# RWKV block with routed attention on one core: token norms on VectorE, attention steps gathered in the recurrence, last two attentions interleaved

## The chip, the cores and the metric

The kernel runs on one core of a Trainium2 chip. The metric is the device time of one execution in microseconds, the median of several runs. The engines are TensorE (PE, its weight loads PEld), VectorE (DVE), ScalarE (ACT), GpSimd (POOL) and SyncE (SP, which issues DMAs here). The kernel is written with one instruction stream for each engine, and semaphores between them.

## The reference, cut to what matters

The input x is 4 sequences (batches) of 1024 tokens of 256 channels, all float32. Three layers follow each other, each added to what it reads:

```python
h = x * softmax(tanh(x @ W1 + b1) @ W2 + b2)        # token pooling; weights over the 1024 tokens
u = layernorm(h)
u1 = u + (sigmoid(xr @ Wr) * wkv(k=xk @ Wk, v=xv @ Wv)) @ Wo      # RWKV; xk, xv, xr mix a token's norm with the one before it
u2 = u1 + sigmoid(xr2 @ Wr_ffn) * (relu(xk2 @ Wk_ffn)**2 @ Wv_ffn)  # FFN layer, 1024 hidden features
h = h + u2
g = sigmoid(layernorm(h) @ Wg); idx = top_k(g, 512)  # router
q, k, v = (layernorm(h)[idx] @ Wq, @ Wk, @ Wv)       # 16 heads of 16 channels
h[idx] += g[idx] * (softmax(q k^T / 4) v) @ Wo
```

`wkv` is a recurrence over the tokens, in each channel by itself, with a running maximum pp. It is computed with three scans (maximum, denominator, numerator) and products between them.

## The kernel before, in words

**Laps.** The program is a start, four laps and a tail. Lap i works on four batches at once: b = i has its recurrence, FFN layer and router; a = i-1 has the first part of its attention (the kept 512 tokens, their projections, the maxima of the scores of each query); c = i-2 has the second part (probabilities, values, output); n = i+1 has its pooling, norms and projections k, v, r, all ahead of its own recurrence. `LAPS` (L38) holds these tuples, and each engine's block has a function `iteration(b, a, c, n)` that writes its calls in order by hand. Nothing but that order and the semaphores decides when a thing runs: an engine takes its instructions one after the other, so whatever stands behind a waiting instruction waits too. In the tail, attention 3 runs from its kept tokens to its output.

**Names in the rows.** k, v, r of a batch lie in KB, MB/VR and VR, channels in partitions and 1024 tokens along the row (in two halves of 128 channels, d = 0 and 1). The recurrence is `wkv(b, d, steps)` on VectorE (L1284): steps 0 to 5 make the exponents, ScalarE takes four exponentials of a half (`wkv_exp`, L949), step 7 is the product V of step 5's result and v, steps 8 and 9 are the scans (XN<-EB and XN<-EB,V), 10 to 15 products and sums, then ScalarE makes the quotient by a logarithm and an exponential (`wkv_quotient`, L955), and steps 16 and 17 end in KB. Its `output` on TensorE (L577, rows PA<-WO,KB) is added to XA, the tokens' residual stream (token in partition, 256 channels along the row, eight tiles); then come second norm, mix, and the FFN layer (`hidden`, rows PA<-MA,WKF; `hidden_products`, PA<-WVF,VR). The last part of a lap is the router: `router_logits`, `gates`, and `rank` (L1450 and following), where VectorE compares each token's gate with all others (ABOVE, EQUAL) and TensorE counts (`rank_counts`, L548). GpSimd scatters the tokens that are kept to DRAM (kept_d) by their rank.

**Attention** goes by 16 steps of key tokens (four groups of four heads, four blocks of 128 keys). A step is two pairs of score products (`key_scores`, L686, rows PC<-QS,KS), two exponentials on ScalarE (`exps`, L1049, 128x1024 each), and the products with the values (`values`, L699, rows PO<-PR/AT/SEL,VV), which bring the sums along. `attend` (L745) writes the scores of a step ahead of the values of the one before. The probabilities go round four places, two in PR, one in AT, one in SEL (`SLOTS`, L192), so attention c holds these buffers until its last value. After it, `sums` turns the sums (PC<-IDN,OT), VectorE inverts and spreads them (`inverse_sums`, L1487, PR<-RSUM), TensorE turns them back, VectorE multiplies (`normalise`, OT<-OT,PC), and `head_output` (L734, PC<-WO,OT) gives the output, which GpSimd's scatter-add puts onto the result in DRAM. The first part of attention is `kept` (turns the kept rows), `query_key`, `own_values`, `stack` (lays heads out at partitions), and 32 `query_scores` (PC<-KS,QS), each followed by a maximum on VectorE (NM<-PC), with `maxima_rows` after 16 and 32.

**Places in PSUM.** PA is a ring of three banks, PC one of two pairs of banks, PO one bank for the values. A place of a ring is claimed by TensorE when the one that used it last has been emptied:

```python
banks = Ring([PA[:, i, :] for i in range(3)], s_pa, bank_emptied)
pairs = Ring([PC[:, i, :, :] for i in range(2)], s_pc, pair_emptied)
```

**Order around the change.** In lap i TensorE first takes steps 8 to 15 of attention c, sums, kept tokens of a, inverse sums, head output, values and first projection of a, and only then `output(b)`. Steps 0 to 7 were taken in the ranking of the lap before, one ahead of each two count groups and the last four behind. VectorE has the recurrence alone in its order but for `inverse_sums` ahead of step 7 of half 1 and `normalise` behind its step 9. ScalarE writes all tiles with a token's own scale and shift (`apply_norm`, `pooled`, `norm_tokens`, `residual`, `norm2_tokens`, `router_tokens`: eight tiles of 128x256 each per batch). In the last ranking all of steps 0 to 15 of attention 2 and its output are taken (`finish`, L751) before the tail begins.

## Time and profile before

| | |
|---|---|
| median of 3 runs | 1068.25 us (1067.52 to 1068.31) |
| the profiled execution: its own time | 1068.82 us |
| its span | 1067.0 us |
| granted TensorE clock, mean over the span | 0.837 |
| PE busy (weight loads apart) | 810.5 us, 76% (438.4) |
| DVE busy | 585.1 us, 55% |
| ACT busy | 527.1 us, 49% |
| POOL busy | 111.2 us, 10% |
| chain that ended last | PE 51%, DVE 20%, ACT 17%, issue 10%, POOL 1%, DMA 1% |

The span is what the profiler saw of the engines' work; the execution's own time is a little above it. Busy time is the time in which an engine had an instruction under way, so a share of 76% says nothing of where the other 24% lie. The chain is the list of work that, followed back from the last instruction, set the end: at each step to what released it. "issue" is time in which the engine waited for nothing that the profile shows. The granted clock is the share of full speed that TensorE was given in a stretch: 1.0 is 2.4 GHz, 0.5 is 1.2 GHz, and a number between them a mix.

### The profile page before, as it was taken

Reading aid. Unit: us, or ns where it says so; the run is one execution under the profiler, and the core shown is the slowest. Engines: PE = TensorE matmul, PEld = TensorE weight load, DVE = VectorE, ACT = ScalarE, POOL = GpSimd, SP = SyncE. Lnnn points to the kernel's source line nnn. Section 1 sums busy time; section 2 is a strip of 40 time slices with the busy share of each in tenths; the row PEclk is TensorE's granted clock in tenths of the full one; section 3 lists DMA queues with packets and bytes.
Section 4 is the critical chain, followed back from the end, with each engine's and each line's share of the span. In section 5 each row is a group of like instructions: output and inputs, shape, how many; then the busy total and the mean of one; then the engine's idle time right before and its main releaser. Section 6 shows DMA issues by size and latency. Waiting matters only on the chain.

```text
span 1067.0 us, 9524 instructions
## 1 busy us (share of the span) xinstructions
PE 810.5 (76%) x3428; PEld 438.4 (41%) x3428; DVE 585.1 (55%) x934; ACT 527.1 (49%) x735; POOL 111.2 (10%) x103
## 2 busy tenths in 40 slices
PE   3640699880599878956899888956799896887785
PEld 2310465630446535411655636411655563252223
DVE  1459614479855557572665576573665765017511
ACT  3344376343476262667265353678265335832381
POOL 0100001015000010130300010040200001220002
PEclk8685699895789889965889989975889997995588
DMA  7000000011000000100100000000100000110001
GB/s 281 0 0 1 0 1 20 1 59 40 1 1 1 22 1 22 41 21 20 20 0 1 3 21 22 2 21 0 34 7 1 22 1 25 39 20 1 3 3 20
DMA packets 19805, 21.24 MB, mean 20 GB/s; under 512 B 4269, under 2 KB 17319, under 8 KB 19504
## 3 DMA queue, kind: packets, MB, share of 16 engines
q1 hardware_dynamic: 15920, 16.42, 4.8%
q0 software_dynamic: 3840, 4.22, 2.3%
q8 instruction: 28, 0.46, 0.2%
q14 instruction: 17, 0.14, 0.0%
HBM read 11.96 MB, written 10.78 MB: 21 GB/s over the span
## 4 chain that ended last, share of the span: by engine, by line
PE 51%; DVE 20%; ACT 17%; issue 10%; POOL 1%; DMA 1%; SPq 0%; DVEq 0%; ACTq 0%; POOLq 0%
PE PA L607 9%; PE PA L573 7%; PE PA L619 7%; DVE NM L1479 4%; PE PO L710 3%; PE PC L741 3%; PE PA L597 3%; PE PA L584 3%; PE PC L675 3%; PE PC L640 2%; PE PC L695 2%; ACT PR L1055 2%; PE PC L664 2%; ACT KB L884 2%; ACT SEL L1055 1%
## 5 line engine op out<-in xcount | busy, mean ns | idle before, releaser
L1479 DVE TENSOR_REDUCE NM<-PC 128x2 f32<-128x1024 f32 x128 | 151.4, 1217 | 101.9 <-PE PC L675 101.8
L607 PE MATMUL PA<-MA,WKF 128*128 128x512 f32 x256 | 138.8, 678 | 0.5 <-ACT V L1000 0.5
L619 PE MATMUL PA<-WVF,VR 128*128 128x256 f32 x512 | 119.7, 389 | 5.2 <-ACT VR L1002 5.2
L619 PEld LDWEIGHTS PA<-WVF,VR 128*128 128x128 f32 x512 | 97.5, 194 | 27.1 <-issue 7.0
L695 PE MATMUL PC<-QS,KS 64*128 64x512 f32 x256 | 69.8, 576 | 47.7 <-ACT PR L1055 34.2
L675 PE MATMUL PC<-KS,QS 64*128 64x512 f32 x256 | 68.0, 557 | 24.3 <-DVE NM L1479 20.2
L695 PEld LDWEIGHTS PC<-QS,KS 64*128 64x128 f32 x256 | 27.1, 218 | 119.4 <-ACT PR L1055 68.8
L607 PEld LDWEIGHTS PA<-MA,WKF 128*128 128x128 f32 x256 | 49.4, 210 | 59.7 <-issue 55.5
L422 POOL TENSOR_TENSOR RS<-VE,HALF 128x4 f32<-128x4 f32 x16 | 16.2, 1014 | 545.3 <-DVE VE L1425 394.4
L1055 ACT ACTIVATE PR<-PC 128x1024 f32<-128x1024 f32 x64 | 62.4, 1029 | 19.6 <-PE PC L695 19.6
L1000 ACT ACTIVATE V<-PA 128x512 f32<-128x512 f32 x64 | 37.9, 592 | 62.9 <-PE PA L607 62.8
L584 PE MATMUL PA<-WO,KB 128*128 128x256 f32 x128 | 31.7, 407 | 47.7 <-DVE KB L1359 47.7
L675 PEld LDWEIGHTS PC<-KS,QS 64*128 64x128 f32 x256 | 25.7, 211 | 83.4 <-DVE NM L1479 50.5
L418 POOL TENSOR_TENSOR HOLD<-HALF 128x1 f32<-128x1 f32 x25 | 17.5, 699 | 341.5 <-ACT MA L1071 247.7
L1491 DVE RECIPROCAL RSUM<-PC 128x32 f32<-128x32 f32 x8 | 2.9, 357 | 88.5 <-PE PC L721 88.5
L584 PEld LDWEIGHTS PA<-WO,KB 128*128 128x128 f32 x128 | 25.9, 205 | 54.7 <-issue 29.9
L710 PE MATMUL PO<-PR,VV 128*32 128x512 f32 x256 | 43.6, 760 | 0.6
L436 POOL DMA_INDIRECT kept_d<-KBT,RANK x32 | 42.9, 1340 | 9.0 <-issue 9.0
L741 PE MATMUL PC<-WO,OT 128*128 128x256 f32 x128 | 33.9, 431 | 11.8 <-DVE OT L1502 11.8
L710 PE MATMUL PO<-AT,VV 128*32 128x512 f32 x128 | 41.2, 729 | 1.2 <-ACT SEL L1055 1.2
L1002 ACT ACTIVATE VR<-V 128x512 f32<-128x512 f32 x64 | 40.3, 630 | 2.0
L710 PE MATMUL PO<-SEL,VV 128*32 128x512 f32 x128 | 41.2, 729 | 0.0
(175 smaller groups left out, 1429.4 us busy)
## 6 DMA issues: line engine op xcount, KB each, us to landing
HXS<-in_x SPq DMA_DIRECT2D x4, 1024.0 KB, 5.5
out_tokens<-XA SPq DMA_DIRECT2D x8, 512.0 KB, 2.9
SEL<-kept_d SPq DMA_DIRECT2D x4, 512.0 KB, 3.6
WKF<-in_w_kf SPq DMA_DIRECT2D x1, 1024.0 KB, 7.4
...
```

What stands on the lines that cost most here:

```text
L436: pool.indirect_dma_start(out=kept_d, out_offset=bass.IndirectOffsetOnAxis(ap=RANK[:, t:t + 1], axis=0), in_=KBT[:, t, :], in_offset=None, ...
L573: m = pe.matmul(dst, w[:, c, P * d:P * d + P], src[:, c, TQ * q:TQ * q + TQ], start=c == 0, stop=c == CH - 1)
L584: m = pe.matmul(dst[:, C * j:C * j + C], KB[:, d, P * t:P * t + P], WO[:, d, :], start=d == 0, stop=d == CH - 1)
L607: m = pe.matmul(dst, WKF[:, c, P * block:P * block + P], MA[:, c, TQ * q:TQ * q + TQ], start=c == 0, stop=c == CH - 1)
L619: m = pe.matmul(dst[:, C * j:C * j + C], HID[:, f, P * t:P * t + P], WVF[:, f, :], start=f == 0, stop=f == NF - 1)
L675: m = pe.matmul(dst[:, r, :], QS[64 * r:64 * r + 64, j, P * t:P * t + P], KS[64 * r:64 * r + 64, j, :], start=True, stop=True)
L695: m = pe.matmul(dst[:, i, :], KS[64 * i:64 * i + 64, j, P * t:P * t + P], QS[64 * i:64 * i + 64, j, :], start=True, stop=True)
L710: m = pe.matmul(PO[32 * i:32 * i + 32, :], VV[:, t, 4 * g + i, :], probs[:, i % 2, :], start=t == 0, stop=t == KT - 1, tile_position=(0, 3 ...
L741: m = pe.matmul(dst[:, 0, C * i:C * i + C], OT[:, g, P * t:P * t + P], WO2[:, g, :], start=g == 0, stop=g == NG - 1)
L1002: act.activation(HID[:, f % NF, :], tmp, ACT.Square).then_inc(s_hid[0], 1)
L1055: act.activation(SLOTS[(2 * step + n) % 4], src, ACT.Exp, scale=0.25).then_inc(s_p[0], 1)
L1479: dve.tensor_reduce(NM[:, t, 2 * j:2 * j + 2], src, AX.X, ALU.max, negate=True).then_inc(s_nm[0], 1)
```

## The change

Four things are done together; the work itself, its sizes and its types stay.

1. **Token tiles on VectorE.** The tiles that ScalarE wrote with scale and shift of a token (`pooled`, `norm_tokens`, the residual, the second norm, the router's tokens) are now written by VectorE with a tensor_scalar, each right behind the shift that it needs.
2. **Attention steps gathered.** Of attention c, the ranking now takes steps 0 and 1 instead of 0 to 7, and the next lap's recurrence takes 2 to 15 instead of 8 to 15. The counts go to PO instead of a bank of PA; r's projections of batch n stand between counts. ScalarE takes the first four exponentials of lap 0's recurrence between r's copies.
3. **Output first.** `output(b)` now stands directly behind step 15's scores; last values, sums, kept tokens, own values and both projections come behind it, between second norm and FFN layer, and inverse sums and head output between the first hidden features. The spread sums go to EE and PP instead of PR, attention's output to EE instead of MA.
4. **Last two attentions interleaved.** Attention 2's steps 2 to 15 are taken in the tail with the first part of attention 3 between them. So that both find room, attentions 2 and 3 have their probabilities in VR, the FFN layer's buffer of hidden features (`LATE`), and attention 3's rows of maxima lie in EB.

Besides, GpSimd takes the second norm ahead of the scatter-add; SyncE's load of the kept gates is a call of its own, which comes last in the tail; energies stand ahead of `maxima_rows`; one table load of ScalarE by hand stands ahead of `norm` instead of at the lap's start.

The diff, cut to its core:

```diff
-        SLOTS = [PR[:, 0, :, :], PR[:, 1, :, :], AT[:, :, :],
+        EARLY = [PR[:, 0, :, :], PR[:, 1, :, :], AT[:, :, :],
                  SEL[:, :, :].rearrange("p t c -> p (t c)").rearrange("p (i n) -> p i n", n=CAP)]
+        LATE = [VR[:, i, c, :].rearrange("p (i n) -> p i n", n=CAP) for i in range(2) for c in range(CH)]
+        SLOTS = [EARLY, EARLY, LATE, LATE]
...
+        RWIDE = [wide.rearrange("p (g t w) -> p g t w", g=2, t=KT) for wide in GT]
...
@@ GpSimd, iteration @@
+                second_norm(b, 0)
+                second_norm(b, 1)
                 if c is not None:
                     scatter_add(c)
-                second_norm(b, 0)
-                second_norm(b, 1)
...
@@ SyncE, after the laps @@
-            kept(B - 1, B - 2)
+            kept_rows(B - 1, None)
             max_rows(B - 1, 0)
             max_rows(B - 1, 1)
+            kept_gates(B - 1, B - 2)
...
@@ TensorE, iteration @@
                 if c is not None:
-                    attend(c, range(8, 16))
+                    attend(c, range(2, 16))
+                output(b)
+                if c is not None:
                     values(c, NG * KT - 1)
                     sums(c)
                 if a is not None:
                     kept(a)
-                if c is not None:
-                    inverse_sums(c)
-                    head_output(c)
+                norm2(b, 0)
                 if a is not None:
                     own_values(a, 0)
                     own_values(a, 1)
                     query_key(a, 0)
-                output(b)
+                norm2(b, 1)
                 if a is not None:
                     query_key(a, 1)
+                hidden(b, 0)
+                if c is not None:
+                    inverse_sums(c)
...
+                if c is not None:
+                    head_output(c)
+                hidden(b, 2)
...
+                rank_clear(b)
+                for i in range(NT // 2):
+                    if n is not None and i < 2:
+                        project(n, "r", range(i, i + 1))
+                    if a is not None and i >= 2:
+                        key_scores(a, i - 2)
+                    rank_counts(b, 2 * i)
+                    rank_counts(b, 2 * i + 1)
+                if a is not None:
+                    values(a, 0)
+                if n is not None:
+                    project(n, "r", range(2, 4))
+            def tail(c, a):
+                attend(c, range(2, 10))
                 kept(a)
+                attend(c, (10,))
                 query_key(a, 0)
+                attend(c, (11,))
                 query_key(a, 1)
+                attend(c, (12,))
+                for i in range(3):
+                    stack(a, i)
+                    query_scores(a, 2 * i)
+                    query_scores(a, 2 * i + 1)
+                    attend(c, (13 + i,))
+                values(c, NG * KT - 1)
+                some_scores(a, 6, 8)
+                stack(a, 3)
+                sums(c)
...
@@ ScalarE, iteration @@
-                act.preload_act_table_set("natural_log_exp_and_others")
-                for i in range(4):
-                    wkv_exp(b, 0, i)
+                some_exps(c, (2,))
+                if b:
+                    for i in range(4):
+                        wkv_exp(b, 0, i)
                 r_exp(b, 0)
-                some_exps(c, (8, 9))
+                some_exps(c, range(3, 8))
                 wkv_quotient(b, 0, 0)
-                some_exps(c, (10,))
+                some_exps(c, (8,))
                 wkv_exp(b, 1, 0)
                 wkv_exp(b, 1, 1)
                 wkv_quotient(b, 0, 1)
-                some_exps(c, (11,))
+                some_exps(c, (9,))
                 wkv_exp(b, 1, 2)
                 wkv_exp(b, 1, 3)
                 r_exp(b, 1)
-                some_exps(c, (12,))
-                residual(b, 0)
-                some_exps(c, (13,))
-                residual(b, 1)
+                some_exps(c, range(10, 14))
+                wkv_quotient(b, 1, 0)
+                wkv_quotient(b, 1, 1)
                 some_exps(c, (14, 15))
...
@@ VectorE @@
+            def apply_norm(tiles, dst, src, scale, shift, done):
+                for t in tiles:
+                    dve.tensor_scalar(dst[:, t, :], src[:, t, :], scale[:, t:t + 1], shift[:, t:t + 1],
+                                      ALU.mult, ALU.add).then_inc(done[0], 1)
...
+            def residual(b):
+
+                eng.wait_ge(s_sh[0], upto(b, s_sh, 2))
+                eng.wait_ge(s_out[0], upto(b, s_out, 0))
+                apply_norm(range(NT), XA, hx(b), RSX[:, b % 2, 0:NT], SHR[:, b % 2, :], s_xa)
...
-                wkv(b, 0, range(16))
+                wkv(b, 0, range(6))
+                residual(b)
+                wkv(b, 0, range(7, 16))
                 wkv(b, 1, range(4))
                 wkv(b, 0, (16,))
                 wkv(b, 0, (17,))
                 wkv(b, 1, (4, 5))
-                if c is not None:
-                    inverse_sums(c)
-                wkv(b, 1, (7, 8, 9))
-                if c is not None:
-                    normalise(c)
-                wkv(b, 1, range(10, 18))
+                wkv(b, 1, range(7, 18))
```

**TensorE, end of lap 2's recurrence.** Before, from the last values of attention 0 (PO) to the second projection of attention 1's keys (AT,WK); `output` is PA<-WO,KB:

```order
L710 MATMUL PO<-PR,VV 32x512 x4
L710 MATMUL PO<-AT,VV 32x512 x2
L710 MATMUL PO<-SEL,VV 32x512 x2
L721 MATMUL PC<-IDN,OT 128x128 x16
L631 MATMUL PC<-IDN,SEL 128x128 x8
L730 MATMUL PC<-IDN,PR 128x128 x16
L741 MATMUL PC<-WO,OT 128x256 x16
L650 MATMUL PA<-WV,AT 128x256 x8
L640 MATMUL PC<-AT,WQ 128x512 x4
L584 MATMUL PA<-WO,KB 128x256 x16
L640 MATMUL PC<-AT,WK 128x512 x4
```

After, from step 15's scores on:

```order
L703 MATMUL PC<-QS,KS 128x512 x4
L720 MATMUL PO<-PR,VV 32x512 x4
L592 MATMUL PA<-WO,KB 128x256 x16
L720 MATMUL PO<-AT,VV 32x512 x2
L720 MATMUL PO<-SEL,VV 32x512 x2
L731 MATMUL PC<-IDN,OT 128x128 x16
L639 MATMUL PC<-IDN,SEL 128x128 x8
L514 MATMUL PA<-IDN,VR 128x128 x8
L658 MATMUL PA<-WV,AT 128x256 x8
L648 MATMUL PC<-AT,WQ 128x512 x4
L514 MATMUL PA<-IDN,VR 128x128 x8
L648 MATMUL PC<-AT,WK 128x512 x4
```

The output moved from behind the sums, the kept rows' turning, the head output, the values and one projection to a place ahead of all of them.

**VectorE, half 1 of the recurrence of lap 2.** Before (PR<-RSUM spreads the inverted sums, OT<-OT,PC normalises):

```order
L1315 SCALAR_TENSOR_TENSOR EB<-PP,DECN 128x1024
L1318 TENSOR_TENSOR EB<-KB,PP 128x1024
L1491 RECIPROCAL RSUM<-PC 128x32 x2
L1495 COPY PR<-RSUM 128x1024 x2
L1322 TENSOR_TENSOR V<-EB,VR 128x1024
L1328 SCALAR_TENSOR_TENSOR XN<-EB 128x1024
L1331 SCALAR_TENSOR_TENSOR XN<-EB,V 128x1024
L1502 TENSOR_TENSOR OT<-OT,PC 128x1024 x2
L1337 TENSOR_TENSOR EB<-MB,XN 128x1024
```

After, the same steps of the recurrence:

```order
L1323 SCALAR_TENSOR_TENSOR EB<-PP,DECN 128x1024
L1326 TENSOR_TENSOR EB<-KB,PP 128x1024
L1330 TENSOR_TENSOR V<-EB,VR 128x1024
L1336 SCALAR_TENSOR_TENSOR XN<-EB 128x1024
L1339 SCALAR_TENSOR_TENSOR XN<-EB,V 128x1024
L1345 TENSOR_TENSOR EB<-MB,XN 128x1024
```

Inverting, spreading and normalising left the recurrence; they now stand behind the second norm's statistics (here the spreading, now to EE and PP) and behind the mix:

```order
L1208 BN_AGGR MV<-STATS 128x2 x4
L1381 TENSOR_SCALAR VE<-MV 128x4
L1504 RECIPROCAL RSUM<-PC 128x32 x2
L1508 COPY EE<-RSUM 128x1024
L1508 COPY PP<-RSUM 128x1024
L1217 SCALAR_TENSOR_TENSOR SH<-MV,RS 128x4
L1212 TENSOR_SCALAR VR<-XA,RS,SH 128x256 x4
L1395 TENSOR_TENSOR EB<-XN 128x512 x2
```

**TensorE, tail.** Before, the first part of attention 3 began only behind attention 2's head output (PC<-WO,OT):

```order
L721 MATMUL PC<-IDN,OT 128x128 x16
L730 MATMUL PC<-IDN,PR 128x128 x16
L741 MATMUL PC<-WO,OT 128x256 x16
L631 MATMUL PC<-IDN,SEL 128x128 x8
L640 MATMUL PC<-AT,WQ 128x512 x4
L640 MATMUL PC<-AT,WK 128x512 x4
L650 MATMUL PA<-WV,AT 128x256 x8
L664 MATMUL PC<-QHL,STK 128x512 x4
L664 MATMUL PC<-KHL,STK 128x512 x4
```

After, from the turning of attention 3's kept rows on, steps of attention 2 (PC<-QS,KS and PO<-VR,VV) stand between its pieces:

```order
L639 MATMUL PC<-IDN,SEL 128x128 x8
L703 MATMUL PC<-QS,KS 128x512 x4
L720 MATMUL PO<-VR,VV 32x512 x4
L648 MATMUL PC<-AT,WQ 128x512 x4
L703 MATMUL PC<-QS,KS 128x512 x4
L720 MATMUL PO<-VR,VV 32x512 x4
L648 MATMUL PC<-AT,WK 128x512 x4
L703 MATMUL PC<-QS,KS 128x512 x4
L720 MATMUL PO<-VR,VV 32x512 x4
L672 MATMUL PC<-QHL,STK 128x512 x4
L672 MATMUL PC<-KHL,STK 128x512 x4
L683 MATMUL PC<-KS,QS 128x512 x4
```

Attention 3's kept rows, projections and first scores moved ahead of attention 2's last six steps; all of them but the values claim pairs of PC.

## Rows read from the trace of the kernel before

**Rows 1.** Stretches: length, busy us (instructions) of PE, PEld, DVE, ACT, POOL; granted clock, DMA.

```profile
236.91:287.53 50.62, 11.77 (x34) 8.06 (x35) 44.41 (x36) 23.08 (x28) 17.32 (x10) 0.56 0.07 21
287.53:315.10 27.57, 26.24 (x98) 14.93 (x98) 16.91 (x40) 17.61 (x26) 2.05 (x2) 0.88 0.00 0
432.11:448.77 16.66, 15.84 (x133) 7.19 (x131) 8.65 (x25) 10.53 (x13) 0.00 (x0) 1.00 0.00 1
448.77:531.66 82.89, 56.38 (x248) 25.34 (x247) 48.30 (x42) 49.27 (x60) 20.50 (x18) 0.71 0.09 18
531.66:561.74 30.08, 28.39 (x103) 15.57 (x101) 16.82 (x40) 18.64 (x26) 2.05 (x2) 0.83 0.05 5
675.84:802.66 126.82, 97.79 (x479) 47.26 (x477) 73.81 (x106) 78.44 (x99) 22.57 (x20) 0.80 0.07 13
904.18:984.10 79.92, 65.35 (x320) 30.56 (x320) 25.11 (x25) 38.54 (x46) 15.45 (x18) 0.86 0.11 21
```

**Rows 2.** Timeline of VectorE, lap 3: start, us, instruction, idle before it and releaser.

```profile
706.39 1.22 DVE L1322 TENSOR_TENSOR V<-EB,VR 128x1024 f32<-128x1024 f32 x1 [6.51 <-ACT EB L953]
...
747.76 0.36 DVE L1491 RECIPROCAL RSUM<-PC 128x32 f32<-128x32 f32 x1 [17.89 <-PE PC L721]
...
769.52 1.22 DVE L1356 SCALAR_TENSOR_TENSOR EB<-VR,EB 128x1024 f32<-128x1024 f32 x1 [4.69 <-ACT EB L959]
772.73 1.23 DVE L1359 TENSOR_TENSOR KB<-V,EB 128x1024 f32<-128x1024 f32 x1 [1.99 <-ACT EB L962]
```

**Rows 3.** Timeline of ScalarE: first exponentials of lap 3's recurrence.

```profile
702.40 2.00 ACT L953 ACTIVATE MB<-MB 128x1024 f32<-128x1024 f32 x2
```

**Rows 4.** Page, part 5: attention's exponentials, busy us and mean ns of one.

```profile
L1055 ACT ACTIVATE PR<-PC 128x1024 f32<-128x1024 f32 x64 | 62.4, 1029 | 19.6 <-PE PC L695 19.6
```

**Rows 5.** Timeline of TensorE, attention steps at either clock, lap 3.

```profile
692.31 0.74 PE L695 MATMUL PC<-QS,KS 64*128 64x512 f32 x4
...
695.43 1.06 PE L710 MATMUL PO<-PR,VV 128*32 128x512 f32 x8
...
709.29 1.71 PE L695 MATMUL PC<-QS,KS 64*128 64x512 f32 x4 [6.65 <-ACT PR L1055]
710.93 1.93 PE L710 MATMUL PO<-PR,VV 128*32 128x512 f32 x8
```

**Rows 6.** Timeline of ScalarE, lap 3: four of the eight tiles of XA.

```profile
735.18 2.07 ACT L884 ACTIVATE XA<-HXS,SHR,RSX 128x256 f32<-128x256 f32 x4
```

**Rows 7.** Timeline of VectorE, lap 3: narrow compares of the ranking.

```profile
894.51 0.35 DVE L1457 TENSOR_SCALAR ABOVE<-EE,GC 128x256 bf16<-128x256 f32 x1
894.77 0.61 DVE L1460 TENSOR_SCALAR ABOVE<-EE,GC 128x768 bf16<-128x768 f32 x1
```

**Rows 8.** Timeline of ScalarE, lap 0: last copy of r, first exponentials.

```profile
64.88 0.60 ACT L929 ACTIVATE VR<-PA 128x512 f32<-128x512 f32 x1 [1.12 <-PE PA L573]
...
67.31 2.00 ACT L953 ACTIVATE MB<-MB 128x1024 f32<-128x1024 f32 x2
```

**Rows 9.** Timeline of VectorE, lap 0: first scan after those exponentials; wait in the ranking.

```profile
72.46 2.28 DVE L1328 TENSOR_TENSOR_SCAN XN<-EB 128x1024 f32<-128x1024 f32 x1
...
232.34 0.55 DVE L1457 TENSOR_SCALAR ABOVE<-EE,GC 128x640 bf16<-128x640 f32 x1 [3.45 <-PE PA L555]
```

**Rows 10.** Timeline of TensorE: stalls in the FFN stretches of laps 0 and 2.

```profile
194.06 7.01 PE L619 MATMUL PA<-WVF,VR 128*128 128x256 f32 x18 [3.59 <-ACT VR L1002]
...
610.29 1.95 PE L531 MATMUL PC<-W,MB 128*128 128x1 f32 x16 [2.59 <-DVE NM L1479]
...
626.25 0.57 PE L675 MATMUL PC<-KS,QS 64*128 64x512 f32 x2 [4.89 <-DVE NM L1479]
```

**Rows 11.** Timeline of TensorE, lap 3: head output, values and the first projection.

```profile
758.04 9.62 PE L741 MATMUL PC<-WO,OT 128*128 128x256 f32 x32 [4.22 <-DVE OT L1502]
767.50 3.62 PE L650 MATMUL PA<-WV,AT 128*128 128x256 f32 x16
```

**Rows 12.** Timeline of VectorE, tail: the first sixteen maxima.

```profile
965.70 18.33 DVE L1479 TENSOR_REDUCE NM<-PC 128x2 f32<-128x1024 f32 x16 [10.21 <-PE PC L675]
```

326 lines of the change are left out of this document (157 added, 169 removed).

## The prediction, as it was put on record

> **What bounds the kernel now.** I read the busy shares first, then the chain of waits, then stretch by stretch. No engine is full over the span, and the chain passes from TensorE to VectorE and ScalarE and back, so the program must be read in laps. A lap has a ranking, a recurrence, a change-over (from the first output matmul to the first query score) and an FFN stretch. In the stretches [rows 1] the reader is to see that lap 2's recurrence takes 82.89 us although VectorE, which carries it, works 48.30 of them; lap 1's, with no old attention beside it, takes 50.62. The timeline of VectorE in lap 3, whose recurrence is like lap 2's, says where the rest goes [rows 2]: 17.89 us behind the sums of the old attention, which stand ahead of its product V in its own queue, 6.51 for exponentials, 4.69 and 1.99 for the quotient on ScalarE, which is held by the old attention's output. The 6.51 come from ScalarE's order: sixteen attention exponentials, then a table load, then the recurrence's first at 702.40 [rows 3]. In the FFN stretches TensorE works nearly all the time, and what it loses are single stalls [rows 10].
>
> **The change, step by step.** All walks use durations of the profiled execution, 1068.8 us by its own time for a span of 1067.0; the median of the runs is 1068.25, so the sum is taken off either alike.
>
> *Lap 0, start.* ScalarE copied the last part of r at 64.88 and only then began four exponentials (two pairs of 2.00) [rows 8]; the scan they feed began at 72.46 [rows 9]. Now the exponentials stand between the copies, and the scan waits for the last copy alone, since it overwrites what r's matmuls read. That copy comes 0.7 us later than before, because pooling and statistics now follow each other on VectorE, where they overlapped across two engines, while the norm tiles take less. Scan at 66.2: **-6.2**.
>
> *Norms on VectorE.* ScalarE needs 2.07 us for four tiles [rows 6]. For a VectorE instruction of 128x256 with per-partition scalars the trace has a compare: 0.35 us, the next starting 0.26 later [rows 7]. I take 0.26, with bounds of 0.15 and 0.6, half a ScalarE tile's pace and a little above it: eight tiles take 2.1 us. The Trainium skill (VectorE: DVE Perf Modes, The TRN2 errata) prices such an instruction at 58 cycles and half the columns; that would be an estimated 0.19 us, 0.5 us less for eight tiles, and the sum would be some 2 us lower; the compare's measured pace decides here.
>
> *FFN stretches.* ScalarE no longer holds TensorE while it writes norm tiles: lap 0 gets back its stall of 3.59 [rows 10], 0.5 of another and 0.8 at its change-over, **-4.9**. In laps 1 to 3 the energies and scores no longer wait until the first half of the maxima is turned into rows: 2.59 [rows 10] goes. The 4.89 came from statistics that waited for ScalarE's pooling; VectorE now has 6.4 us more of its own there, so only part goes: VectorE is the next to be late. With the lower clock after each stall I get -5.5, -3 and -2.6, **-11.1**. Router tiles on VectorE delay the gates by 0.4 in laps 1 and 2, **+0.8**.
>
> *Ranking and residual.* In lap 0 VectorE waited 3.45 us for counts queued behind r's matmuls [rows 9]; now r's parts stand between counts: **-3.4**. The residual's 2.1 us stand on VectorE where it had 1.2 us of idle in lap 1: **+1.0**.
>
> *Lap 1's change-over.* It took 27.57 us with TensorE busy 26.24 [rows 1]. The turning of the kept rows, their values (3.62 [rows 11]) and one projection, 7.9 us together, were hidden in the recurrence and now come after the output. The output starts at the lower clock, 2.3 more, since nothing runs before it; 1.8 of gaps fill up: **+8.4**.
>
> *Laps 2 and 3, from the first compare of the ranking to the first score.* Before: 16.66 + 82.89 + 30.08 = 129.6, and 126.8 in lap 3 [rows 1]. Three parts make the time after.
> (a) Ranking: its own work is 8.65 [rows 1], and six of eight attention steps leave it. 9.1.
> (b) Recurrence with fourteen steps. VectorE's own work is 48.3, less 5.5 for sums and normalising, which leave, and 2.1 for the residual: 44.9. Waits that stay: 2 before V; 1 for the logarithm, as five steps stand ahead of it; 3 for the second half's exponentials, behind steps 8 and 9; 3 at the quotient behind steps 10 to 13; the quotient's own two exponentials, 3; and step 14's pair and values ahead of the output on TensorE, 1.5. 13.5, so 58.4. A step needs 2.06 us of ScalarE (two of 1.029 [rows 4]), while TensorE needs 0.74 + 1.06 at the high clock and 1.71 + 1.93 at the low one [rows 5]; I let each burst begin low.
> (c) Change-over: TensorE's 28.39 of before, and what moved behind the output: head output (9.62 at a clock that rose under way [rows 11], 7.1 at the high level), values 3.6, a projection 3.4, sums, their inverse and the kept rows' turning 5, last values 1.1: 20.2. The old slow parts, 3, fall away; waits for the kept rows' transfer and two others add 3. 48.5. Sums and normalising on VectorE, and the attention's output on ScalarE, run beside these.
> Sum 116.0: **-13.6** and **-10.8**.
>
> *Queues moved.* GpSimd now takes the second norm before the scatter-add (four scatters ahead of it before); the adds end some 15 us before the gate of the FFN needs EE. SyncE's load of the kept gates waits for them, the maxima's transfer behind it has 50 us to spare. In the tail this load goes last. Each costs nothing; without that cover it would cost the adds' 8 us.
>
> *Tail.* From the end of the last ranking to the sixteenth maximum: 79.92 us, TensorE busy 65.35 [rows 1], the maxima themselves 18.33 for sixteen [rows 12]. Now attention 2 and the start of attention 3 are interleaved, but all of it goes through the two pairs of PC, each claimed only when the one two back is emptied. A walk: steps 2 to 9, 16 us; kept rows, projections, steps 10 to 12, 18; stacking and steps 13 to 15 with six maxima, 20; the rest, 28. 82: overlap gives nothing, as each stage hands the pair to another engine. **+2**, bounds -14 (only the engines' work counts) and +12 (low clock).
>
> *Clock.* I walked (c) at the high clock, yet the change-overs were granted 0.83 and 0.88 [rows 1]: +2 in each of three, **+6**.
>
> Sum: -6.2 -4.9 -11.1 +0.8 -3.4 +1.0 +8.4 -13.6 -10.8 +2 +6 = **-31.8**, 1068.25 - 31.8 = **1036.5**.
>
> **Rivals.**
> *The recurrence is bound by TensorE at the low clock.* For it: lap 2's recurrence had 0.71 granted, idle between bursts. Fourteen steps of 3.64 are 51 us beside idle before each burst; +9 in laps 2 and 3, +8 in the tail: 1062. Against: bursts of five and four steps are long enough that I expect the clock back. 0.12.
> *The tail overlaps after all* and the fuller queue keeps the clock up: -14 - 6, 1017. For it: TensorE's 65 us of 80 leave room. 0.18.
> *Slower.* Place: the change-overs of laps 1 to 3, now 31 + 43 + 43 us of matmuls that nothing hides, with short waits on PC and PA between them. At the low clock each such us costs another. From a third of this work at the low level on (39 us) the gain is gone; at half of it, +59 - 38 gives 1089. For it: the recurrence hands them a low clock. The Trainium skill (TensorE: Matmul & The Clock Gate, A second HAM failure mode) describes matmuls that cycle through PSUM banks with short idles, whose clock swings between its levels; by that rule this rival's time would come out. The trace agrees that the clock swings (0.56 to 1.00 [rows 1]). Against: change-overs were granted 0.83 and more with gaps of their own. 0.08.
> That the change does not do what it says (the waits merely move to the quotient) is the first rival's case at its worst.
>
> **How the numbers follow.** Forecast 0.62, rivals 0.12, 0.18, 0.08. Its own parts err by 5 or so each; the range 1012 to 1063 takes in the first two rivals. A measurement tells 0.2%, 2 us, from no change. All but the slower rival and a badly missed first one are faster: 0.89, 0.03 the same, 0.08 slower.
>
> **What would show it.** Right: no wait of VectorE for sums inside the recurrence; lap 2's ranking near 9 us, recurrence 58, change-over 48 with clock above 0.8; lap 1's change-over near 36; sixteenth maximum of the tail 82 us after the ranking. Wrong: recurrences over 67 with clock 0.5 throughout; change-overs over 60; a tail of 66.

## The result, and the profile after

The changed kernel takes **1058.18 us** by the median of four runs (1052.46 to 1058.51), the kernel before 1068.28; the ratio is 0.9894, with an interval of 0.986 to 0.9928. It is faster by 1.1%, 10 us, where 31.8 were forecast, and lies inside the stated range (1012 to 1063) but far from its middle. The profiled execution took 1058.45 us, its span 1056.4.

The page of the changed kernel: busy time of the engines, the granted clock in tenths by 40 slices of the span, the chain by engine.

```profile
PE 804.9 (76%) x3428; PEld 436.5 (41%) x3428; DVE 632.6 (60%) x1098; ACT 455.1 (43%) x575; POOL 108.0 (10%) x103
...
PEclk9685699975699999877999999888989978758599
...
PE 48%; DVE 27%; ACT 12%; issue 9%; DMA 1%; POOL 1%; SPq 0%; DVEq 0%; POOLq 0%; ACTq 0%
```

VectorE has 47 us more than before, ScalarE 72 less: the tiles that moved. The chain gives VectorE 27% of the span instead of 20%. The clock's slices stand at 9 (90% or more) in lap 2's change-over and at 8 and 9 in the FFN stretches, and go down to 7 and 5 in the tail.

Stretches of the changed kernel, columns as in [rows 1]: lap 1's recurrence and change-over; lap 2's ranking, recurrence, change-over and hidden features 8 to 15; lap 3's change-over; from the last ranking to the turning of attention 3's first sixteen maxima, and a part of that.

```profile
224.30:276.80 52.50, 7.29 (x10) 2.69 (x10) 47.06 (x44) 17.22 (x18) 14.60 (x10) 0.53 0.07 20
276.80:328.70 51.90, 48.80 (x167) 26.08 (x167) 27.89 (x56) 23.57 (x32) 2.05 (x2) 0.90 0.00 1
426.60:435.60 9.00, 8.33 (x91) 4.49 (x89) 8.41 (x24) 5.17 (x7) 0.00 (x0) 0.92 0.00 0
435.60:491.20 55.60, 37.73 (x174) 10.45 (x174) 46.90 (x44) 42.80 (x48) 13.40 (x10) 0.75 0.03 10
491.20:557.60 66.40, 59.28 (x253) 34.85 (x253) 31.98 (x62) 28.55 (x40) 9.24 (x10) 0.97 0.10 16
593.20:620.30 27.10, 20.91 (x51) 7.56 (x51) 26.26 (x79) 9.27 (x16) 3.94 (x2) 0.94 0.07 22
720.70:792.30 71.60, 64.58 (x252) 38.34 (x250) 32.10 (x62) 28.57 (x40) 9.22 (x10) 0.88 0.10 15
...
876.30:974.19 97.89, 79.45 (x353) 35.79 (x353) 25.58 (x25) 43.79 (x50) 15.27 (x18) 0.78 0.07 15
914.90:944.90 30.00, 24.06 (x94) 8.15 (x89) 8.35 (x8) 14.40 (x15) 0.00 (x0) 0.54 0.00 1
```

Read against [rows 1], the ranking of lap 2 went from 16.66 to 9.00 us and its recurrence from 82.89 to 55.60, near what was walked (9.1 and 58.4); what it had hidden now stands in the change-over, with TensorE busy 59.28 of 66.40 us. The last two rows are new: 97.89 us from the last ranking to the turned maxima, and inside it 30 us in which TensorE was busy 24.06 and was granted 0.54.

All stretches, from the timelines of both profiled executions. A change-over is taken here from the recurrence's end (VectorE's last product KB<-V,EB) to the first matmul of the FFN's gates, since the change put a stacking behind the first score. The end is ScalarE's last instruction; 8.8 us follow it in the changed kernel and 8.9 in the one before. The column "forecast" has the prediction's terms, its clock term divided over the three change-overs.

| stretch | before, us | after, us | forecast | measured |
|---|---|---|---|---|
| start to end of lap 0's recurrence | 113.2 | 107.9 | -6.2 | -5.2 |
| lap 0, change-over and FFN | 111.4 | 107.7 | -4.9 | -3.7 |
| lap 0, ranking | 12.2 | 8.7 | -3.4 | -3.5 |
| lap 1, recurrence | 50.7 | 52.5 | +1.0 | +1.9 |
| lap 1, change-over | 40.3 | 51.9 | +10.4 | +11.6 |
| laps 2 and 3, ranking with recurrence | 99.1, 98.1 | 64.6, 63.5 | -62.6 | -69.1 |
| lap 2, change-over | 43.1 | 66.4 | +20.4 | +23.3 |
| lap 3, change-over | 41.3 | 71.6 | +21.8 | +30.3 |
| laps 1 to 3, from the gates to the next ranking | 104.5, 101.5, 78.1 | 98.1, 99.7, 75.0 | -10.3 | -11.3 |
| last ranking to the end | 164.6 | 180.1 | +2 | +15.5 |
| sum | | | -31.8 | -10.2 |

VectorE in lap 3, the rows that answer to [rows 2]: product V of either half, the quotient's two steps (start, us, instruction, idle before it and releaser).

```profile
678.85 1.23 DVE L1330 TENSOR_TENSOR V<-EB,VR 128x1024 f32<-128x1024 f32 x1 [2.87 <-ACT EB L950]
...
698.65 1.23 DVE L1367 TENSOR_TENSOR KB<-V,EB 128x1024 f32<-128x1024 f32 x1 [1.28 <-ACT EB L959]
...
703.53 1.23 DVE L1330 TENSOR_TENSOR V<-EB,VR 128x1024 f32<-128x1024 f32 x1 [1.19 <-ACT EB L950]
...
717.18 1.22 DVE L1364 SCALAR_TENSOR_TENSOR EB<-VR,EB 128x1024 f32<-128x1024 f32 x1 [1.12 <-ACT EB L956]
719.52 1.22 DVE L1367 TENSOR_TENSOR KB<-V,EB 128x1024 f32<-128x1024 f32 x1 [1.12 <-ACT EB L959]
```

The 17.89 us behind the sums are gone, V waits 2.87 and 1.19, the quotient 1.1 to 1.3 a time where it waits.

Eight token tiles of 128x256 on VectorE, by line and form (busy us, mean ns of one, idle before): the first norm, with scale and shift, and the pooling, with a scale alone.

```profile
L1212 DVE TENSOR_SCALAR KB<-HXS,SCR,SHN 128x256 f32<-128x256 f32 x32 | 10.7, 409 | 0.0
...
L1241 DVE TENSOR_SCALAR HXS<-HXS,PW 128x256 f32<-128x256 f32 x32 | 9.0, 344 | 0.0
```

TensorE in hidden features 8 to 15 of lap 2: the stalls there now.

```profile
601.69 0.50 PE L683 MATMUL PC<-KS,QS 64*128 64x512 f32 x2 [1.47 <-DVE NM L1489]
...
610.27 0.50 PE L683 MATMUL PC<-KS,QS 64*128 64x512 f32 x2 [2.34 <-DVE NM L1489]
...
618.04 0.49 PE L683 MATMUL PC<-KS,QS 64*128 64x512 f32 x2 [1.00 <-DVE NM L1489]
```

Three waits for maxima, 4.8 us, and three shorter ones of 1.4 us together stand where [rows 10] had one of 4.89 in this half (its 2.59 lay just ahead of hidden feature 8). The window 593.20:620.30 above suggests why: VectorE is busy 26.26 of 27.10 us. The experiments on the token tiles test it.

### The profile page after: what moved, and what is told of

Its sections match the earlier page's. It is cut to its first block, busy times and chain, and to the rows that moved or that the text cites. A ratio compares the mean times of both kernels' runs of the same rounds, so it can differ in the third digit from the quotient of the medians.

```text
span 1056.4 us, 9531 instructions
## 1 busy us (share of the span) xinstructions
PE 804.9 (76%) x3428; PEld 436.5 (41%) x3428; DVE 632.6 (60%) x1098; ACT 455.1 (43%) x575; POOL 108.0 (10%) x103
## 4 chain that ended last, share of the span: by engine, by line
PE 48%; DVE 27%; ACT 12%; issue 9%; DMA 1%; POOL 1%; SPq 0%; DVEq 0%; POOLq 0%; ACTq 0%
PE PA L615 8%; PE PA L627 7%; PE PA L581 6%; DVE NM L1489 5%; PE PO L720 4%; PE PA L592 3%; PE PA L605 3%; PE PC L683 3%; PE PC L751 2%; PE PC L648 2%; PE PC L703 2%; DVE XN L1339 2%; ACT VR L1044 2%; DVE STATS L1204 2%; PE PC L531 2%
## 5 line engine op out<-in xcount | busy, mean ns | idle before, releaser
L615 PE MATMUL PA<-MA,WKF 128*128 128x512 f32 x256 | 132.1, 650 | 0.6 <-DVE MA L1407 0.6
L627 PE MATMUL PA<-WVF,VR 128*128 128x256 f32 x512 | 117.2, 385 | 0.0
L592 PE MATMUL PA<-WO,KB 128*128 128x256 f32 x128 | 37.0, 456 | 85.6 <-DVE KB L1367 85.6
L1044 ACT ACTIVATE VR<-PC 128x1024 f32<-128x1024 f32 x64 | 62.2, 1032 | 40.5 <-PE PC L703 39.8
L703 PEld LDWEIGHTS PC<-QS,KS 64*128 64x128 f32 x256 | 27.3, 223 | 122.3 <-ACT PR L1044 39.7
L615 PEld LDWEIGHTS PA<-MA,WKF 128*128 128x128 f32 x256 | 47.7, 201 | 55.5 <-issue 50.7
L592 PEld LDWEIGHTS PA<-WO,KB 128*128 128x128 f32 x128 | 29.1, 233 | 96.8 <-issue 51.3
L683 PEld LDWEIGHTS PC<-KS,QS 64*128 64x128 f32 x256 | 24.8, 204 | 90.3 <-DVE NM L1489 39.9
L905 ACT ACTIVATE XN<-PA,VEC 128x512 f32<-128x512 f32 x32 | 23.6, 777 | 49.6 <-PE PA L514 49.3
L720 PE MATMUL PO<-VR,VV 128*32 128x512 f32 x256 | 42.5, 746 | 1.2 <-ACT VR L1044 0.6
L998 ACT ACTIVATE VR<-V 128x512 f32<-128x512 f32 x64 | 40.3, 630 | 2.0
L933 ACT ACTIVATE VR<-PA 128x512 f32<-128x512 f32 x32 | 19.1, 597 | 49.1 <-PE PA L581 49.1
L581 PE MATMUL PA<-MB,WK 128*128 128x512 f32 x64 | 31.5, 644 | 6.3 <-DVE MB L1221 4.5
L581 PE MATMUL PA<-XN,WR 128*128 128x512 f32 x64 | 34.9, 689 | 0.0
```

Source lines behind the costliest of these rows:

```text
L581: m = pe.matmul(dst, w[:, c, P * d:P * d + P], src[:, c, TQ * q:TQ * q + TQ], start=c == 0, stop=c == CH - 1)
L592: m = pe.matmul(dst[:, C * j:C * j + C], KB[:, d, P * t:P * t + P], WO[:, d, :], start=d == 0, stop=d == CH - 1)
L615: m = pe.matmul(dst, WKF[:, c, P * block:P * block + P], MA[:, c, TQ * q:TQ * q + TQ], start=c == 0, stop=c == CH - 1)
L627: m = pe.matmul(dst[:, C * j:C * j + C], HID[:, f, P * t:P * t + P], WVF[:, f, :], start=f == 0, stop=f == NF - 1)
L683: m = pe.matmul(dst[:, r, :], QS[64 * r:64 * r + 64, j, P * t:P * t + P], KS[64 * r:64 * r + 64, j, :], start=True, stop=True)
L703: m = pe.matmul(dst[:, i, :], KS[64 * i:64 * i + 64, j, P * t:P * t + P], QS[64 * i:64 * i + 64, j, :], start=True, stop=True)
```

## The experiments

All ratios are to the kernel before, run on the same chip. The changed kernel was run once more as their base. Timelines of the same instructions agree within 0.1 us from run to run in most stretches; what varies is where the clock falls. Lap 3's change-over is such a place: 71.6 us in the changed kernel and in two runs with another tail, but 69.2 and 68.8 in two more whose instructions are the same up to there.

Of the tail the expectations count to the sixteenth maximum and give 94.3 us for the changed kernel. That was read off grouped rows and is too short; here the tail is counted to the turning of these maxima, whose row is exact (97.9 us). This stretch varies too. In ten profiled executions that have the changed kernel's last ranking and tail, instruction for instruction, it took 92.9, 93.3, 93.8, 95.1, 95.2, 97.9 (three times), 98.4 and 98.6 us. So a difference from 97.9 us is certain only to about 5 us.

> The changed kernel itself, on the chip of the three runs beside it, as their base. Both theories: 1052 to 1059 us, 0.989 of before; first clock levels of the tail as in its profile (0.54 from the attention 2 steps between the stackings on).

Measured: 1057.07 us, ratio 0.9892 (0.987 to 0.9913); 97.9 us from the last ranking to the turned maxima, as in the first profile.

### The tail

```diff
-                attend(c, range(2, 10))
+                attend(c, range(2, 16))
+                values(c, NG * KT - 1)
+                sums(c)
+                inverse_sums(c)
+                head_output(c)
                 kept(a)
-                attend(c, (10,))
                 query_key(a, 0)
-                attend(c, (11,))
...
```

> Only the tail undone: attention 2 runs to its output before the first part of attention 3 begins, all else as changed. Theory 1 (the interleaving itself costs: short pieces that pass through the two pairs of PC lower the clock and hand a pair from engine to engine): the sixteenth maximum comes 81 to 83 us after the last ranking instead of 94.3, clock 0.9 or more until the projections; whole kernel 11 to 14 us faster than the changed one, about 1044. Theory 2 (what the tail lost is only the cover of the last ranking, which now holds two steps instead of three to four): sequential order gives the same time within 3 us. Theory 3 (the interleaving does hide work and something else is slow): 4 us or more slower.

Measured: 1047.87 us, ratio 0.98 (0.9779 to 0.982), 9.2 us faster than the changed kernel beside it. To the turned maxima, and the fourteen steps alone:

```profile
876.09:963.11 87.02, 72.72 (x352) 32.23 (x353) 25.10 (x25) 43.07 (x50) 15.46 (x18) 0.83 0.10 19
876.09:906.00 29.91, 27.93 (x168) 7.55 (x168) 0.17 (x1) 26.32 (x30) 8.33 (x10) 0.92 0.12 36
```

87.0 us instead of 97.9: theory 1 holds, and the kernel gained less than expected. Against the spread of the changed tail the gain is 6 to 12 us. The burst is granted 0.92, the whole 0.83. The sequential tail has its low stretch as well, later:

```profile
935.00:963.00 28.00, 20.38 (x67) 7.93 (x65) 18.28 (x16) 8.85 (x9) 0.00 (x0) 0.57 0.00 1
```

But there, from about 948 on, a score follows the one before it every 1.13 us, and TensorE waits 0.34 us before each for VectorE's maximum, so a low clock costs little.

> The tail in another order: attention 2's steps 2 to 15 in one burst, then its sums, inverse and head output between projections, stackings and scores of attention 3. Theory 1: burst at the full clock (14 steps in 29 us), then the sixteen maxima bound by VectorE (19.5 us) with the head output beside them; sixteenth maximum 74 to 78 us after the ranking, whole kernel 16 to 20 us faster than the changed one. Theory 2: at most 5 us faster. Theory 3: slower than the changed one.

```diff
+                attend(c, range(2, 16))
+                values(c, NG * KT - 1)
                 kept(a)
...
+                sums(c)
                 query_key(a, 0)
...
+                inverse_sums(c)
+                some_scores(a, 2, 4)
...
                 head_output(c)
...
+                some_scores(a, 10, 16)
```

Measured: 1045.61 us, ratio 0.9788 (0.977 to 0.9806), but 86.7 us to the turned maxima: the overlap of attention 2's end, which I had priced at 7 us, gives 0.3 there. My expectation missed.

> The changed tail, but attention 2's steps in three bursts (2 to 9, 10 to 12, 13 to 15) instead of one by one between projections and stackings. Open: whether the tail's 9.3 us lie in the one-by-one steps themselves (each pair of PC handed on between ScalarE and VectorE, at a clock of 0.54) or in attention 3's work coming between attention 2's at all. First: most of it comes back, sixteenth maximum 84 to 88 us after the last ranking instead of 94.3, kernel 6 to 9 us faster than the changed one. Second: within 2 us of the changed one.

```diff
-                attend(c, (10,))
+                attend(c, range(10, 13))
                 query_key(a, 0)
-                attend(c, (11,))
                 query_key(a, 1)
-                attend(c, (12,))
+                attend(c, range(13, 16))
...
-                    attend(c, (13 + i,))
```

Measured: 1043.53 us, ratio 0.9773 (0.9744 to 0.9801). 89.0 us instead of 97.9, with attention 3's kept rows and projections still between attention 2's steps, and its stackings and scores behind them:

```profile
871.25:960.27 89.02, 73.76 (x352) 34.46 (x353) 25.75 (x25) 43.35 (x50) 15.29 (x18) 0.84 0.08 17
```

Against the spread of the changed tail this is 4 to 10 us. So it is not attention 3's work between the steps as such that costs, but single steps between projections, stackings and scores. Whether the single step or its turn with the maxima is the worse, this run doesn't separate. One round of the changed tail on TensorE, from one step's values to the next one's, and the turning of the maxima:

```profile
923.42 1.93 PE L720 MATMUL PO<-VR,VV 128*32 128x512 f32 x8
925.28 1.22 PE L672 MATMUL PC<-QHL,STK 32*128 32x512 f32 x4
926.31 1.05 PE L672 MATMUL PC<-KHL,STK 32*128 32x512 f32 x4
927.62 0.79 PE L683 MATMUL PC<-KS,QS 64*128 64x512 f32 x2 [0.27 <-ACT QS L1027]
928.63 0.80 PE L683 MATMUL PC<-KS,QS 64*128 64x512 f32 x2 [0.21 <-ACT KS L1029]
929.74 0.80 PE L703 MATMUL PC<-QS,KS 64*128 64x512 f32 x2 [0.32 <-DVE NM L1489]
930.88 0.80 PE L703 MATMUL PC<-QS,KS 64*128 64x512 f32 x2 [0.34 <-DVE NM L1489]
931.60 1.93 PE L720 MATMUL PO<-VR,VV 128*32 128x512 f32 x8
...
974.19 1.01 PE L691 MATMUL PA<-IDN,NM 128*8 128x128 f32 x4 [1.86 <-DVE NM L1489]
```

A round of values, two stackings, two scores and a step's two pairs takes 8.18 us (923.42 to 931.60), of which its seven entries are busy some 7.4, all at the low clock: values 1.93 where [rows 5] have 1.06. TensorE is nearly full and yet slow. In the other executions of the same tail the same 30 us were granted 0.54 to 0.66. The Trainium skill (TensorE: Matmul & The Clock Gate, A second HAM failure mode) describes a clock that swings when matmuls cycle through PSUM banks with short idles; the trace agrees in so far as this stretch of short groups with idles of 0.2 to 0.3 us was granted 0.54. But the burst goes round the same two pairs, with idles of 0.2 to 0.4 us before many of its scores, and was granted 0.92, so going round the pairs does not by itself bring the low clock.

> On the kernel with the sequential tail: the last ranking as before too, counts in a bank of PA, steps 0 to 3 of attention 2 between counts, 4 to 7 behind. Theory 2 (the 6 us that the sequential tail still lacks against before are the steps that left the last ranking): the time from the last ranking's start to the end falls from 170.8 us to 164 to 166, whole kernel 5 to 6 us faster than with the sequential tail, about 1042. Rival (they are clock and the busy buffer): within 1.5 us of it.

```diff
+                dst = banks.claim(eng, b, "rank") if b == B - 1 else PO
...
+                    if n is None:
+                        attend(a, (i,))
...
+                if n is None:
+                    attend(a, range(4, 8))
```

Measured: 1042.13 us, ratio 0.9756 (0.9723 to 0.979), 5.7 us below the sequential tail; the two intervals overlap. From the last ranking's start to the end 165.5 us, from its end to the turned maxima 80.0, as before:

```profile
876.95:956.96 80.01, 66.04 (x321) 30.78 (x321) 25.08 (x25) 38.86 (x46) 15.47 (x18) 0.85 0.10 20
```

From the last ranking's start to the end the sequential tail had taken 170.8 us, so the steps that had left the ranking cost 5.3 us net: 7.0 behind it, less what they take in it. The tail's loss has these two parts, then: 97.9 to 87.0 by the order of the steps (6 to 12 us by the spread above), 87.0 to 80.0 by the steps that had left the last ranking.

### The token tiles

> Of the token tiles, those of the FFN stretches (pooling, first norm, router) go back to ScalarE in laps 0 to 3, in the order of before; energies stay ahead of the turning of the maxima. Theory V (VectorE bounds the second half of the hidden features, 26.3 us busy of 27.1 in lap 2): the three or four stalls behind maxima there go, the wait of about 4.9 us for pooled tokens returns; the FFN stretches of laps 1 to 3 together 1 to 6 us shorter. Rival C (the stalls come from TensorE's order of scores and stackings): no change within 1 us in laps 1 to 3, and lap 0 3 us longer in either case.

```diff
@@ VectorE @@
-                apply_norm(range(lo, hi), KBT[:, :, 0:C], XA, RS3, SH3, s_ti)
...
-                    pooled(n, range(4))
...
-                    norm_tokens(n)
...
@@ ScalarE @@
+                    pooled(n)
+                for f in range(10, 13):
+                    hidden(b, f)
+                router_tokens(b, 0)
...
+                    norm_tokens(n)
```

Measured: 1044.24 us, ratio 0.9772 (0.9752 to 0.9791), 12.8 us faster than the changed kernel. Hidden features 8 to 15 of laps 1 and 2 take 21.9 and 23.2 us instead of 27.3 and 27.3, and lap 2's read:

```profile
587.46:610.71 23.25, 20.44 (x53) 7.51 (x52) 20.18 (x60) 14.20 (x28) 3.94 (x2) 0.93 0.08 26
```

VectorE is busy 20.18 of 23.25. Of the wait for pooled tokens 2.34 us came back, not 4.9; why is not shown. Theory V holds, with more than was expected: the stretches from the gates to the next ranking got 5.7 and 6.0 us shorter in laps 1 and 2 and 0.9 longer in lap 3, 10.8 in all for 1 to 6. The rest lies where the edit does not reach: 4.1 us less in the tail (93.8 us to the turned maxima instead of 97.9, by the same instructions), 1.6 less in lap 1's change-over, 3.1 more in lap 2's. The expectation of the combined kernel below speaks of 5 us behind the 32nd maximum, from the same grouped rows; by exact rows the two kernels are alike there.

> Of the token tiles of the FFN stretches, the first norm's and the router's go back to ScalarE, pooling stays on VectorE. Theory V (VectorE bounds the hidden features 8 to 15): it gets back the 4.1 us a lap of these tiles there, but not the 2.2 us of pooling, and ScalarE has less to do than with all three: 9 to 14 us faster than the changed kernel, hidden 8 to 15 in 22 to 24 us in laps 1 and 2 instead of 27.3. Rival P (the run with all three gained by pooling on ScalarE, next to the energies, which starts the statistics in one piece): at most 5 us faster than the changed kernel.

Measured: 1047.3 us (1042.86 to 1047.62), ratio 0.979 (0.9758 to 0.9823): hidden 8 to 15 in 24.8 and 23.3 us, the first a little over the forecast of 22 to 24. The kernel is 9.8 us faster than the changed one by the median: theory V. The pooling's own share is within the spread.

> The eight VectorE tiles of the first norm of the next batch are written a second time, ahead of the real ones, to a free buffer (laps 0, 1, 2). One block of eight takes 2.7 us in the profile. Theory V: nearly all of it shows in laps 1 and 2, where VectorE bounds the hidden features 8 to 15, and in lap 0 nothing or little: 4 to 6 us slower than the changed kernel, more if the clock falls. Rival C (VectorE has room behind the maxima, 37 us idle for lap 2's scores): 1 us slower at most.

```diff
+                    for t in range(NT):
+                        dve.tensor_scalar(MB[:, t // 4, C * (t % 4):C * (t % 4) + C], HXS[:, n % 2, t, :], PW[:, t:t + 1], PW[:, t:t + 1],
+                                          ALU.mult, ALU.add)
                     norm_tokens(n)
```

Measured: 1062.38 us (1054.4 to 1064.65), ratio 0.9932 (0.9902 to 0.9961), some 4 us slower by the ratio, with intervals that overlap. The stretches say more: hidden 8 to 15 take 30.5 and 31.9 us instead of 27.3, for 2.7 us of VectorE's work. In laps 1 and 2 each us on VectorE there is a us of the stretch or more. This run also has lap 3's change-over, instruction for instruction the changed kernel's, at another clock:

```profile
729.10:795.30 66.20, 59.15 (x252) 34.79 (x252) 31.99 (x62) 28.48 (x40) 9.23 (x10) 0.97 0.10 17
```

66.20 us at 0.97, where the changed kernel took 71.60 at 0.88. That is chance of the clock as far as the runs show: 68.8 to 71.7 us came from programs alike up to there.

### What gave the 2.9 to 4.7 us before hidden feature 8

From the first FFN products to hidden feature 8 laps 1 to 3 took 28.4, 26.5 and 21.2 us before, and 23.7, 23.6 and 18.3 after. The prediction had put this down to the energies.

> The turning of the first sixteen maxima stands ahead of the energies again on TensorE and ScalarE. If the 4.7 and 2.9 us that laps 1 and 2 gained between the first products and the hidden features 8 come from this order, they go back: laps 1 and 2 each 2.5 to 5 us longer there, but a part is given back in the hidden features 8 to 15, where VectorE then has fewer maxima waiting; 3 to 9 us slower in all. Rival (VectorE's work sets the sum of both groups, so the place of the energies is of no account): within 1.5 us.

```diff
+                if a is not None:
+                    maxima_rows(a, 0)
                 if n is not None:
                     energies(n)
-                if a is not None:
-                    maxima_rows(a, 0)
```

Measured: 1057.35 us, ratio 0.9875 (0.9833 to 0.9917); 23.6, 23.6 and 18.3 us. The place of the energies alone is of no account.

> The last stacking of heads stands behind the third one again, ahead of the first score, on TensorE and ScalarE (as before; the change had put it behind the first score and a hidden feature). Open: the 4.7, 2.9 and 2.9 us that laps 1 to 3 gained between the first FFN products and hidden feature 8, which the place of the energies did not explain. Theory L (the scores start earlier against the gates there, so VectorE is no longer late with the maxima): some of the stall of 2.6 us returns in each lap, and the stretch from the recurrence's end to the gates gets 1 to 3 us shorter; the kernel within 2 us of the changed one. Rival: the stretch to hidden feature 8 keeps its 23.7 us, and the gain is of another cause.

Measured: 23.7, 23.6, 18.3 us again, theory L falls. From the recurrence's end to the gates laps 1 to 3 took 50.8, 68.0 and 68.1 us instead of 51.9, 66.3 and 71.6, the last two at other clocks. The kernel was faster by the median (1049.4, of 1044.53 to 1053.97; ratio 0.9797, 0.9758 to 0.9835); whether that is the edit or the clock, its last use below tells.

The timeline of all engines before, lap 3, then shows the third candidate:

```profile
843.37 0.68 DVE L1484 TENSOR_TENSOR OT<-PA,OT 8x512 fp32r<-8x512 f32 x1 [5.37 <-ACT OT L1047]
843.97 2.33 DVE L1479 TENSOR_REDUCE NM<-PC 128x2 f32<-128x1024 f32 x2
...
845.23 0.29 PEld L675 LDWEIGHTS PC<-KS,QS 64*128 64x128 f32 x2 [2.88 <-DVE NM L1479]
845.23 0.79 PE L675 MATMUL PC<-KS,QS 64*128 64x512 f32 x2 [2.59 <-DVE NM L1479]
```

VectorE's low part of the turned maxima (OT<-PA,OT) waited 5.37 us with the seventeenth maximum behind it, and TensorE waited for that. The change had moved this instruction behind the router's statistics. Moved back alone it gives no time, for the engines then wait for each other in a circle; so the next kernel also turns the maxima ahead of the energies, as before.

> Both together: the turning of the maxima ahead of the energies again (which alone changed nothing), and on VectorE the low parts of these rows behind the first FFN quarter, ahead of the seventeenth maximum; the second can't be had without the first. Theory M: the stretch from the first FFN products to hidden feature 8 goes from 23.7, 23.6, 18.3 us back to 26 to 28, 26 to 27 and 20.5 to 21.5, and the kernel is 5 to 10 us slower than the changed one. Rival: under 1.5 us in these stretches.

```diff
                 ffn(b, 0)
+                if a is not None:
+                    max_low(a, 0)
                 all_maxima(a, 16, 18)
...
                 router(b, 0)
-                if a is not None:
-                    max_low(a, 0)
```

Measured: 1065.96 us, ratio 0.9961 (0.9943 to 0.9979); 27.2, 26.8 and 21.0 us, and the wait is back (VectorE, lap 2):

```profile
599.57 0.68 DVE L1494 TENSOR_TENSOR OT<-PA,OT 8x512 fp32r<-8x512 f32 x1 [9.51 <-ACT OT L1036]
```

Theory M holds in all three laps, and the price, 7 to 9 us of the kernel by ratio and by median, is within what was expected. One wait at the head of VectorE's queue was worth most of the net gain of the change.

### Smaller parts

> The residual's eight tiles go back to ScalarE, behind attention steps 11 and 12, all else as changed. Lap 1's recurrence gets its 1.9 us back (VectorE carries it there). In laps 2 and 3 VectorE had 8.7 us of waits beside 46.9 of work: if the waits are for ScalarE, its 4.1 us more make the recurrence 1 to 4 us longer; if VectorE's own work decides, 2 to 3 us shorter. I expect the first in both laps and a kernel within 4 us of the changed one.

Measured: 1057.81 us, ratio 0.9896 (0.9869 to 0.9923). The recurrences of laps 2 and 3 are 1.1 us longer, as expected; lap 1's stays at 52.5, against my expectation. So what lengthened lap 1 by 1.9 us is not the residual's place. ScalarE's rows show it: before, the exponentials began as soon as VectorE's exponents were there; in the changed kernel they stand behind the last copy of r, whose projection the change had put behind the counts.

```profile
241.27 2.00 ACT L953 ACTIVATE MB<-MB 128x1024 f32<-128x1024 f32 x2 [7.26 <-DVE MB L1307]
...
230.43 0.60 ACT L933 ACTIVATE VR<-PA 128x512 f32<-128x512 f32 x1 [1.91 <-PE PA L581]
230.92 1.99 ACT L950 ACTIVATE MB<-MB 128x1024 f32<-128x1024 f32 x2
```

The first row is of the kernel before, 4.4 us behind the start of lap 1's recurrence (236.91); the last two are of the changed kernel, where they begin 6.6 us behind it (224.37). No run moves r's parts back, so the cause is read from the rows, not tested.

> The recurrence's output stands behind attention's last values and sums on TensorE instead of ahead of them (laps 2 and 3). The last values wait for step 15's exponentials, which ScalarE takes behind the quotient: the output starts 3 to 5 us later, and 3 to 4 us of other work are done in that time, so the first hidden feature comes 1 to 3 us later and the kernel is 1 to 5 us slower. Rival (nothing waits for the output but what VectorE can catch up): same within 1.5 us.

Measured: 1055.46 us, ratio 0.9866 (0.984 to 0.9892). The first hidden feature came 3.3 us later in lap 2 and 0.9 in lap 3, but lap 3's stretch from there to the gates got 2.9 back, and the kernel is no slower. What output first is worth does not show above the clock's scatter.

### Together

> Three parts of the change undone together: FFN stretch's token tiles on ScalarE, last ranking and tail as before. If the three losses are of different places they add: 12.8 us of the tiles and 14.9 of ranking and tail below the changed kernel's 1057, that is 1029 to 1032. If part of the tiles' gain was clock luck of the tail (5 us of it lay behind the 32nd maximum), 1033 to 1036.

Measured: **1029.52 us** (1028.8 to 1033.24), ratio 0.9634 (0.9603 to 0.9666): faster than before by 3.7%, than the changed kernel by 2.6%. The losses add.

> As the kernel beside it, but with attention 2's end (sums, inverse, head output) between pieces of attention 3's first part instead of ahead of it. The burst order gave 2.3 us over the sequential one with two steps in the ranking; the same is expected here: 1 to 4 us faster than the kernel beside it, 1027 to 1031. Rival: with less low clock to win, no difference within 1.5 us.

Measured: 1029.84 us, ratio 0.9627 (0.9602 to 0.9651): the rival.

> The kernel with the FFN tiles on ScalarE and last ranking and tail as before (1029.5), with the last stacking behind the third. Alone this edit gave 8 us by the median and 4.5 in the profiled execution, with a different clock in the stretches behind it. If it is work saved, 1022 to 1026; if it is where the clock happens to fall, within 4 us of 1029.5.

Measured: 1033.37 us, ratio 0.9654 (0.9624 to 0.9684): no gain. Hidden 8 to 15 got shorter (21.9 us in laps 1 and 2), the stretch behind them up to the projections of k longer (21.4 instead of 19.7). So the 8 us that this edit seemed to give alone are not shown to be the stacking's; they may be the clock's.

## Why the prediction was wrong

**Right.** The wait of VectorE behind the sums and the exponentials was the recurrence's cost, and rankings and recurrences of laps 2 and 3 gave back 69.1 us for 62.6 forecast; the waits that stay were smaller than my 13.5 (VectorE worked 46.90 of 55.60, so 8.7), while its own work was 2.0 above my 44.9. Lap 0's start, ranking and FFN came within 1.2 us each. The change-overs took up what left the recurrence, as walked, and were granted 0.88 to 0.97, so the slower rival did not come. The measured time lies near the first rival's 1062, but not by its way: of its terms the recurrences' +9 each did not come, and only the tail's did.

**Wrong, the tail: 13.5 of the 21.6 us missed, and past the bound of +12.** The step was "A walk: ... 82: overlap gives nothing". Measured are 97.9, and each part is longer than walked: steps 2 to 9 took 19.2 us for 16, kept rows to step 12 20.5 for 18, stackings with steps 13 to 15 25.5 for 20, the rest 32.7 for 28. I had priced the single steps at the high clock although [rows 5] show both levels, and had put the low clock's bound at 12 us. The second failure is in the same step: the walk of 82 is 5 us less than even the sequential order takes with all fourteen steps behind the ranking (87.0). Against the 79.92 of before it charged 2 us for the steps that had stood in front of that point, where 7.0 were measured (87.0 to 80.0). In return the last ranking took 8.8 us instead of 10.7.

**Wrong, the change-overs: 12.6 us.** "48.5" with 2 us for the clock was good to the first score in lap 2 (50.6) and 2.5 short in lap 3 (53.0), but it counted all four stackings before that score, and the last one now stands behind it. From the first score to the gates, lap 2, after and before:

```profile
541.88:557.60 15.72, 14.09 (x45) 5.49 (x45) 8.39 (x7) 8.10 (x12) 1.54 (x1) 1.00 0.17 17
561.74:574.35 12.61, 12.61 (x37) 4.72 (x36) 8.38 (x7) 6.58 (x12) 0.00 (x0) 1.00 0.00 1
```

These 3.1 us, 1.5 of matmuls and the rest waits for ScalarE's copies, account for lap 2's miss of 2.9. What failed is the size of the term (c), more than the stacking's place: with the stacking put back ahead of the first score, lap 1's change-over got 1.1 us shorter, while in lap 2 the first score came at 53.7 us instead of 50.6 and the gates no sooner. In lap 1 the first score came sooner than forecast (33.4 us for 38), and the stretch behind it took 18.5 us at 0.82. In lap 3, 5.4 us more are clock: the same instructions took 66.2 us elsewhere.

**Right in sum, wrong in its reasons: the FFN stretches.** -11.3 for -10.3. The reason "the energies and scores no longer wait until the first half of the maxima is turned into rows" names the wrong instruction; it was VectorE's low part that held the seventeenth maximum. And hidden 8 to 15, where I expected part of 4.89 back, gave 0.9, -0.1 and 0.4 in laps 1 to 3. I wrote "VectorE is the next to be late" and then did not price it. The tile was mis-sized too: 0.33 us from one to the next (2.67 for eight), 0.409 each, where I took 0.26 from a compare with one scalar and bfloat16 output; 0.33 lies within the stated bounds of 0.15 and 0.6, of which the lower is not half a ScalarE tile's pace (half of 0.52 is 0.26). The Trainium skill's price of 58 cycles and half the columns (VectorE: DVE Perf Modes, The TRN2 errata), an estimated 0.19 us, lies farther off; the same section's figure for a float32 tensor_tensor, the columns and 151 cycles at 0.96 GHz, would be an estimated 0.42 us, and the row's 0.409 is 4% below that one.

So the change gained 69.1 us in the rankings and recurrences of laps 2 and 3, paid 65.2 in the change-overs, and lost an avoidable part in two pieces that are no part of what made it gain: some 15 us in last ranking and tail, and 11 to 13 by the tiles of the FFN stretches. Taken back together they gave 27.5.
